# A recommendation model in one kernel: chunks of 1, 3, 4, 4 and 4 tiles, the first in plain fp32, and the scores at the end of a step

### What is the reference?

```
target  = item_table[item_id] + gelu(ln(item_emb @ mm_w + mm_b))
seq_emb = item_table[item_seq]                                  # 50 rows for each batch row
x       = concat([t, seq_emb, t - seq_emb, t * seq_emb])
scores  = where(item_seq == 0, -1e9, relu(x @ aw1 + ab1) @ aw2 + ab2)
hist    = softmax(scores) @ seq_emb
sparse  = stack([like, view, item_id_feat, img_feat, hist])     # 5 fields of 128
w       = sigmoid(relu(mean(sparse) @ se_w1 + se_b1) @ se_w2 + se_b2)
se      = sparse * w
bil     = [(se[i] @ bil_W[i]) * se[j] for i < j]                # 10 of 128
dnn_in  = concat([se, bil])                                     # 1920
xc = dnn_in
for i in range(2):
    xc = dnn_in * (xc @ cross_K[i] + cross_bias[i]) + xc
h = gelu(ln(xc @ w1 + b1)); h = gelu(ln(h @ w2 + b2))
out = sigmoid(h @ w3 + b3)
```

### Which lines change?

The tiles go in chunks of 1, 3, 4, 4 and 4. The opening makes one tile's features and writes them straight into X0. The first chunk takes each product as one fp32 matmul, with the weights where they were loaded; the ring of loaded blocks has five places instead of three, and in later chunks the rest of a block is written over the block itself. Three tiles' groups are laid into the first chunk's steps. A group's scores move from after the step's second block to its end, and VectorE and ScalarE take them up (softmax_max, exps) in the step after; the hidden layer gets a tile of its own for its maximum, and its two-column score region a semaphore of its own. Splits, x_lo and the fc work are set in another order in a step.

```diff
-TILES = (4, 4, 4, 4)
+TILES = (1, 3, 4, 4, 4)
...
+WRING = 5
...
 GROUP_STEPS = {
     4: [[1 + 6 * j + g for g in range(NG)] for j in range(4)],
+    3: [[1 + 8 * j + g + g // 3 for g in range(NG)] for j in range(3)],
...
-        raw = sb("raw", [P, RING, KG * P])
+        raw, Wl = sb_twice("raw", [P, WRING, KG * P], F32, F32R)
         Wh = sb("Wh", [P, RING, KG * P], F32R)
-        Wl = sb("Wl", [P, RING, KG * P], F32R)
...
-        hidT = teT[:, 0, :]
+        hidT = sb("hidT", [P, SUB * P])
...
+        def tail_out(t, a, b):
+
+            if t < TILES[0]:
+                return X0[:, a:b, t * P:(t + 1) * P]
+            return dn[:, a:b, :]
...
-            for item in order:
+            for i, item in enumerate(order):
                 slot = raw_slot[item]
-                sp.wait_ge(raw_free, 1).then_inc(raw_free, -1)
+                old = order[i - WRING] if i >= WRING else ("none",)
+                if old[0] == "w" and old[1] < STREAM - 1:
+                    sp.wait_ge(plain_done, old[1] + 1)
+                elif old[0] == "w":
+                    sp.wait_ge(w_free, 1).then_inc(w_free, -1)
+                elif old[0] == "r":
+                    sp.wait_ge(r_free, 1).then_inc(r_free, -1)
...
+            def plain_products(layer, n, kg):
+                nb, w = span(0), (layer * FEATS + n) * UNITS + kg
+                out, slot = xps[:, n % BANKS, 0:nb], raw_slot["w", w]
+                if kg == 0:
+                    pe.wait_ge(bank_free, 1).then_inc(bank_free, -1)
+                pe.wait_ge(plain_landed[slot], DMA).then_inc(plain_landed[slot], -DMA)
+                for i in range(KG):
+                    k = kg * KG + i
+                    if n == 0:
+                        pe.wait_ge(x_ready, 1).then_inc(x_ready, -1)
+                    last = mm(out, raw[:, slot, i * P:(i + 1) * P], plain_x(layer, k, 0, nb), start=(k == 0), stop=(k == FEATS - 1))
+                    if i == 0 and w:
+                        last.then_inc(plain_done, 1)
+                if kg == UNITS - 1:
+                    last.then_inc(mm_done, 1)
+
+            def plain_w1():
+                T = TILES[0]
+                for k in range(FEATS):
+                    slot = raw_slot["w", BLOCKS + k]
+                    pe.wait_ge(plain_landed[slot], DMA).then_inc(plain_landed[slot], -DMA)
+                    pe.wait_ge(x_ready, 1).then_inc(x_ready, -1)
...
             def step(p):
                 T, k = p.fc, p.k
...
+                if p.open:
+                    hidden()
                 if p.lift is not None:
                     tail_turn(p.lift)
-                if p.open:
-                    hidden()
                 if p.grp:
                     transposes(*p.grp, 0)
 
                 products(p.chunk, p.layer, p.n, 1)
-                if p.open:
-                    score()
...
                 if p.lift is not None:
-                    tail_bilinear()
+                    tail_bilinear(p.lift)
+                if p.open:
+                    score()
...
             def w_lo(w):
                 rs, slot, n = raw_slot["w", w], split_slot(w), width(w)
                 dve.wait_ge(hi_done, 1).then_inc(hi_done, -1)
-                v.tensor_tensor(Wl[:, slot, 0:n], raw[:, rs, 0:n], Wh[:, slot, 0:n].bitcast(F32),
+                v.tensor_tensor(Wl[:, rs, 0:n], raw[:, rs, 0:n], Wh[:, slot, 0:n].bitcast(F32),
                                 ALU.subtract).then_inc(lo_done, 1)
...
             def unit(c, b):
-                if c * STREAM + b + 2 < TOTAL:
+                if STREAM <= c * STREAM + b + 2 < TOTAL:
                     w_lo(c * STREAM + b + 2)
...
                 if c and k == 0:
                     r_lo(c, FEATS - 1)
+                if prev:
+                    x_sum(c, prev[2])
+                if p.summed:
+                    softmax_max(*p.summed)
...
+                if p.open:
+                    hidden_max(p.open[0])
                 if p.summed:
                     history(*p.summed)
-                if p.open:
-                    hidden_max(p.open[0])
...
-                if p.open:
-                    softmax_max(*p.open)
```

More of the change, by code:

```diff
@@ L134, in sb, with sb_twice @@
             return ctx.enter_context(nc.sbuf_tensor(name, shape, dt))
+        def sb_twice(name, shape, first, second):
+            at = -(-nc.sbuf_base // 32) * 32
+            buffer = sb(name, shape, first)
+            assert nc.sbuf_base == at + 4 * shape[1] * shape[2]
+            return buffer, nc.alloc_sbuf_tensor_at(name + "_too", shape, second, offset=at)
         def ps(name, shape):
@@ L210, in h2, with pairs, g2T @@
             return h1[:, j, 0:H2]
-        def g2T(pair, k):
-            return h1[:, 2 * pair:2 * pair + 2, H2 + k * P:H2 + (k + 1) * P]
+        def pairs(T):
+            return [range(2 * q, min(2 * q + 2, T)) for q in range((T + 1) // 2)]
+        def g2T(js, k):
+            return h1[:, js[0]:js[-1] + 1, H2 + k * P:H2 + (k + 1) * P]
         logits = sb("logits", [P, ntiles])
@@ L259, in build @@
         dve_done = sem("dve_done")
-        raw_landed = [sem(f"raw_landed{i}") for i in range(RING)]
-        raw_free = sem("raw_free")
+        raw_landed = [sem(f"raw_landed{i}") for i in range(WRING)]
+        w_free = sem("w_free")
+        r_free = sem("r_free")
         split_free = sem("split_free")
@@ L265, in build @@
         x_ready = sem("x_ready")
+        plain_done = sem("plain_done")
+        plain_landed = [sem(f"plain_landed{i}") for i in range(WRING)]
         x0_free = sem("x0_free")
@@ L318, in build @@
         order = load_order()
-        raw_slot = {item: i % RING for i, item in enumerate(order)}
+        raw_slot = {item: i % WRING for i, item in enumerate(order)}
         TOTAL = CHUNKS * STREAM
@@ L462, in tail_bilinear @@
                 for i in range(4):
-                    last = mm(mps[:, i * P:(i + 1) * P], bil[:, i, :], dn[:, i, :], start=True, stop=True)
+                    last = mm(mps[:, i * P:(i + 1) * P], bil[:, i, :], tail_out(t, i, i + 1)[:, 0, :], start=True, stop=True)
                 last.then_inc(m_ready, 1)
+            def plain_products(layer, n, kg):
[19 more added lines that the diff above has]
+                    pe.wait_ge(x_ready, 1).then_inc(x_ready, -1)
+                    for j in range(T):
+                        if k == 0:
+                            pe.wait_ge(bank_free, 1).then_inc(bank_free, -1)
+                        for a, b in ((0, H1),) if k < FEATS - 1 else ((0, H2), (H2, H1)):
+                            last = mm(xps[:, j, a:b], plain_x(0, k, j * P, (j + 1) * P), raw[:, slot, a:b],
+                                      start=(k == 0), stop=(k == FEATS - 1 and b == H1))
+                            if j == 0 and a == 0:
+                                last.then_inc(plain_done, 1)
+                last.then_inc(mm_done, 2)
+                for j in range(T, BANKS):
+                    pe.wait_ge(bank_free, 1).then_inc(bank_free, -1)
             def products(c, layer, n, kg):
+                if c == 0:
+                    return plain_products(layer, n, kg)
                 Xh, Xl = (X0h, X0l) if layer == 0 else (X1h, X1l)
@@ L484, in products @@
                         m0.then_inc(split_free, 1)
-                        if c and layer == 0 and n == 0 and kg == 0:
+                        if layer == 0 and n == 0 and kg == 0:
                             m1.then_inc(x0_free, 1)
+                        m2.then_inc(w_free, 1)
                 if kg == UNITS - 1:
@@ L490, in w1_products @@
             def w1_products(c):
+                if c == 0:
+                    return plain_w1()
                 T = TILES[c]
+                assert T > 1
                 tiles = [b for b in (0, 1, 3, 2) if b < T]
@@ L512, in w1_products @@
                                 m2.then_inc(mm_done, 1)
+                        if b == 1:
+                            m0.then_inc(w_free, 1)
                 m2.then_inc(mm_done, 1)
@@ L533, in fc_w2, with fc_turn2 @@
                 last.then_inc(fmm_ready, 1)
-            def fc_turn2(pair, bank=FCB):
+            def fc_turn2(js, bank=FCB):
                 pe.wait_ge(h2n_ready, 1).then_inc(h2n_ready, -1)
@@ L539, in fc_turn2 @@
                 for k in range(H2 // P):
-                    for i in range(2):
-                        at = (2 * k + i) * P
-                        last = nc.tensor.transpose(xps[:, bank, at:at + P], h2(2 * pair + i)[:, k * P:(k + 1) * P], ident[:])
+                    for i, j in enumerate(js):
+                        at = (len(js) * k + i) * P
+                        last = nc.tensor.transpose(xps[:, bank, at:at + P], h2(j)[:, k * P:(k + 1) * P], ident[:])
                 last.then_inc(fT_ready, 1)
             def fc_w3(T):
-                pe.wait_ge(g_ready, T // 2).then_inc(g_ready, -(T // 2))
+                pe.wait_ge(g_ready, len(pairs(T))).then_inc(g_ready, -len(pairs(T)))
```

(118 more changed lines are left out.)

84 lines of the change are left out of this document (34 added, 50 removed).

### What does the profiler show before the change?

The page is one execution under the profiler, slowest core; times in us unless marked ns, Lnnn a source line. Parts: engine busy times, 40 slices in busy tenths (PEclk is TensorE's granted clock), DMA queues, the critical chain, the costliest instruction groups (busy, mean ns, idle before and its releaser), DMA issues. The chain is left out here.

```text
span 2284.5 us, 34313 instructions
## 1 busy us (share of the span) xinstructions
PE 1986.7 (87%) x9609; PEld 1537.8 (67%) x9609; DVE 1317.1 (58%) x2531; ACT 895.5 (39%) x1950; POOL 866.3 (38%) x854
## 2 busy tenths in 40 slices
PE   2666649999899989999999989899899989999995
PEld 1344337777677767677776767777677767888884
DVE  3455545666666645566666646566666645445543
ACT  1443423444443235544444235644434233322222
POOL 7777774754646102555546101556530000000000
PEclk6666669999999999999999999999999999999997
DMA  4211113333323442233324352233322352233320
GB/s 137 63 53 51 50 55 101 118 112 100 115 88 109 122 144 81 90 116 106 108 90 121 111 153 75 90 115 111 102 84 81 97 149 84 87 98 99 98 89 5
DMA packets 124363, 220.40 MB, mean 96 GB/s; under 512 B 22272, under 2 KB 50704, under 8 KB 124048
## 3 DMA queue, kind: packets, MB, share of 16 engines
q1 hardware_dynamic: 69440, 148.69, 21.1%
q0 software_dynamic: 27136, 55.63, 8.3%
q10 hardware_dynamic: 27600, 13.90, 2.2%
HBM read 205.27 MB, written 12.85 MB: 95 GB/s over the span
## 5 line engine op out<-in xcount | busy, mean ns | idle before, releaser
L375 POOL DMA_INDIRECT e<-in_item_table,idx_all x800 | 817.2, 1021 | 808.1 <-POOLq L393 585.4
L1014 DVE TENSOR_TENSOR Wl<-raw,Wh 128x640 fp32r<-128x640 f32 (+1 forms) x420 | 338.5, 806 | 343.4 <-DVEq L1013 343.2
L713 ACT ACTIVATE Wh<-raw 128x640 fp32r<-128x640 f32 (+1 forms) x420 | 303.5, 723 | 571.5 <-ACTq L712 570.5
L480 PE MATMUL xps<-X0h,Wh 128*128 128x512 f32 x900 | 369.9, 411 | 17.0 <-PEq L478 17.0
L480 PE MATMUL xps<-X1h,Wh 128*128 128x512 f32 x900 | 366.2, 407 | 6.4 <-PEq L474 6.4
L482 PE MATMUL xps<-X0h,Wl 128*128 128x512 f32 x900 | 356.9, 397 | 0.0
L481 PE MATMUL xps<-X1l,Wh 128*128 128x512 f32 x900 | 356.8, 396 | 0.0
L482 PE MATMUL xps<-X1h,Wl 128*128 128x512 f32 x900 | 356.7, 396 | 0.0
L481 PE MATMUL xps<-X0l,Wh 128*128 128x512 f32 x900 | 355.8, 395 | 0.0
L660 ACT ACTIVATE eT<-aps 128x640 f32<-128x640 f32 x160 | 112.9, 705 | 461.9 <-ACTq L656 459.4
L680 ACT ACTIVATE e<-e,pw 128x128 f32<-128x128 f32 x800 | 248.6, 388 | 15.6 <-ACTq L127 15.6
(11 more groups left out here) (134 smaller groups left out, 2144.1 us busy)
## 6 DMA issues: line engine op xcount, KB each, us to landing
raw<-in_cross_K SPq DMA_DIRECT2D x360, 320.0 KB
raw<-in_w SPq DMA_DIRECT2D x60, 256.0 KB
e<-in_item_table,idx_all POOLq DMA_INDIRECT x800
dnn_scratch<-dn ACTq DMA_DIRECT2D x12, 960.0 KB
raw<-dnn_scratch SPq DMA_DIRECT2D x45, 256.0 KB
dn<-in_embT SPq DMA_DIRECT2D x1, 1024.0 KB, 5.1
img_scratch<-dn ACTq DMA_DIRECT2D x1, 1024.0 KB, 5.4
S<-img_scratch ACTq DMA_DIRECT2D x16, 64.0 KB, 2.6
```

The costliest lines, as they stand in the source:

```text
L375: nc.gpsimd.indirect_dma_start(out=dst, out_offset=None, in_=table, in_offset=bass.IndirectOffsetOnAxis(ap=idx_all[:, t, s:s + 1], axis=0) ...
L480: m0 = mm(out, wh, Xh[:, k, 0:nb], start=(k == 0), stop=False)
L713: af(Wh[:, split_slot(w), 0:n], raw[:, rs, 0:n], ACT.Copy).then_inc(hi_done, 1)
L1014: v.tensor_tensor(Wl[:, slot, 0:n], raw[:, rs, 0:n], Wh[:, slot, 0:n].bitcast(F32), ALU.subtract).then_inc(lo_done, 1)
```

### What were the times without the change?

| what | value |
|---|---|
| median of 3 runs | 2292.17 us (2290.3 to 2296.72) |
| the profiled execution's own time | 2286.61 us |
| span of its trace | 2284.5 us |
| TensorE busy | 1986.7 us (87%) |
| VectorE busy | 1317.1 us (58%) |
| ScalarE busy | 895.5 us (39%) |
| GpSimd busy | 866.3 us (38%) |
| DMA | 220.40 MB, mean 96 GB/s |

### What happened to the run time?

The kernel now needs 2.5% more time.

The changed kernel takes 2351.94 us (median of 9 runs, 2345.68 to 2364.29) against 2296.38 us for the kernel before (10 runs): a ratio of 1.025, interval 1.0226 to 1.0274. It is slower by 56 us.

What follows compares the result with a forecast made beforehand. The prediction took GpSimd's gathers to bound the opening and TensorE the rest. A 97 us gain less 36 lost in chunk one gave 61; 30 from the scores made 91, so 2292 - 91 = 2201; predicted 2200 us, range 2145 to 2250.

Steps and rivals of the forecast that it cites:

- The early start: Opening: three tiles of 53 gathers leave it, about 200 us, so cross products begin near 134 us instead of 334.50.
- The first chunk's end: First chunk: last group not before about 300 us, then seven steps and w1 stage; ends near 370, 36 later than the opening did.
- The products: First chunk: 450 fp32 products cost about 100 us; three-tile chunk: 1350 products shrink from 0.23 us to about 0.17.
- The 97 us forecast for the three-tile chunk: Second chunk, with three tiles: gains 77 us from smaller products, 10 from w1, some 10 from fully connected layers.
- The 30 us of the scores: Step order: scores at the step's end remove most of 56.3 us of hidden-maximum waits; 30 counted, as weight splits may be delayed.
- The stated way to fail: First chunk: staying at 0.65 clock, 33 MB of weights colliding with gathers; 90 us more, ending near 460, total 2292.

### Why was the prediction wrong?

It forecast 2200 us, 91 us faster; the kernel took 2351.94 us against 2296.38, 56 us slower.

**The main cause.** The one-tile chunk costs far more than the three-tile chunk gives back. Opening and first chunk together end at 423.0 us, where the four-tile opening ended at 334.5: 88.5 us lost. The three-tile chunk is 480.4 us long where the first four-tile chunk took 503.6: 23 us won. With the new order inside a step and the new ring, but chunks of 4, 4, 4 and 4, the kernel took 2295.07 us against 2295.24 before, so the whole loss comes with the new chunks. TensorE is busy for 221 of the first chunk's 297 us and for 399 of the three-tile chunk's 480. In the first chunk 53 of the 76 idle us stand ahead of attention's products, in steps that became too short to hide attention; in the three-tile chunk it is about half of the 81, and the rest stands ahead of weights and features. By an estimate from these times, without its idle 76 us the first chunk would still have cost 221 us for the 209 by which the opening became shorter.

**The early start was right.** The first cross product was forecast at 134 us, three tiles' gathers earlier, and came at 125.7.

**The first chunk's end was put near 370 us, with the gathers as its limit; it came at 423, and the gathers were not the limit.** This is the step that failed: the pace of the gathers was taken for that of the chunk, and the chain behind them was not added up. The gathers themselves kept to the forecast: the chunk's last group was to be there at about 300 us, and GpSimd began its last gather at 296.8. But TensorE came to that group only at 331.4, and the seven steps and the w1 stage behind it took 92 us where 70 were forecast. With half the rows of its three tiles gathered, GpSimd did 67 us less and the chunk's steps took 255.0 us, as with all of them (254.7). What held them, as the trace shows it, is attention's chain: scores, maximum, exponentials, 3.0 us of weighing, sum, gate, and the copy queued behind it run in turn on VectorE and ScalarE. The products of one step take TensorE 3.43 us here, so it catches up with that chain and stands, 9.0 to 9.8 us behind the gate of each of the three tiles, which is half of the 56 idle us of these steps. Leaving the weighing out for the seven tiles whose attention rides in the first two chunks took 24 us from these steps, so that part is shown; the rest of the 56 is read from the trace alone. The w1 stage took 42.6 us with TensorE busy for 22.8. The last feature was written by 381.6 us, so the 13.9 us of waits that the trace shows in this stage after that are for weight blocks; the queue that issues the loads stood for 25.2 us until a product freed a place in the ring. No run tried this apart.

**The products were sized right, in part by luck.** The first chunk's fp32 products take about 0.23 us each (fifteen, shown as thirty records, in 3.43 us), 103 us in all, where about 100 were forecast. The forecast took 0.22 us each from products of two columns, and gave no reason why 128 columns should cost no more. A w1 product of 512 columns shows as two records of about 0.43 us where an fp32r matmul of as many columns takes 0.23, 3.8 times as long. The Trainium skill (FP8 and Floating Point Precision, TensorE Precision Notes) gives true fp32 four passes through the array; these records agree. The three-tile products start every 0.174 us, against the forecast 0.17, and TensorE's busy time in that chunk fell by 72 us.

**The 97 us forecast for the three-tile chunk became 23.** They were counted from smaller products (77), a smaller w1 stage (10) and less fully connected work (10), as if nothing but TensorE set the chunk's time. The busy time went, and idle time rose from 33 to 81 us: four tiles' attention rode in shorter steps, and in the w1 stage TensorE stood 15.7 us for split weights, for 4.4 before. With chunks of 1, 4, 4, 4 and 3, where no attention rides in the last, that chunk took 293.7 us in place of 369.2, a gain of 75, and the whole 2304.74 us. The weights were split there as well, so splitting them alone was not what filled the gap; but no next chunk's features were loaded and split beside them either, and what share of the idle time is theirs stays open. Leaving out the weighing took 17 us from the three-tile chunk in its first place. The kernel with that chunk last also moved one tile's attention from the split chunks into the first, for 32 us there, so its 47 us over the changed kernel are not the three-tile chunk's alone.

**The 30 us of the scores were 0.** Of 56.3 us of waits ahead of the scores 30 were counted as gained by moving the scores to the end of a step. With the old chunks and the new order that wait went, and one of 51.2 us appeared ahead of the transposes. The exponentials and the weighing, formerly spread over two steps, now stand in one piece ahead of ScalarE's first copy. Placing that copy ahead of them was worse still, 2506.55 us: VectorE's wait for weighed rows grew from 15.7 to 41.0 us in the three-tile chunk, and TensorE's wait for split weights, over the chunks that carry attention, from 21 to 114 us. With the order put back in the new chunks the kernel took 2404.08 us, so the new order helps there or at least does no harm; how much is left open, since the fully connected work was not put back with it.

Summed up: the forecast was 91 us faster; 53 us were missed in the first chunk, 74 in the three-tile chunk and 30 at the scores, which turns it into 66 us slower; the later chunks and the end add 8, and the profiled executions differ by 73.6.

**The stated way to fail** was the first chunk ending at 460 us through a low clock and collisions of loads and gathers. The end was late, but its steps ran at a granted clock of 0.89, and halving the gathers changed nothing.

### What carries over to other kernels?

When work that rides between matmuls moves into shorter steps, add up its chain over all the engines for one step, not only its slowest engine: it must fit in the step, or the matmul time saved comes back as idle time. A smaller chunk pays more where nothing rides in it (75 us in the last place, 23 in the second), though here even that left the kernel at 2304.74 us, no faster than before. A wait that a new order removes must be looked for at the next semaphore of the same chain before it is counted as gained.

### What was not expected of the hardware?

A short stand cost more than its length. After the wait of 9.41 us in the first chunk the granted clock was 0.50 at first, and the next ten fp32 products (twenty records) took 3.83 us, where ten take 2.50 at a granted clock of 1.00. After the stand of 5.7 us ahead of the first four-tile chunk the granted clock was 0.50 for 5.3 us, the 1.2 GHz level, and the matmuls began every 0.43 us in place of 0.23. With the copy placed first, where TensorE stood most, the granted clock of the three-tile chunk was 0.91 against 0.95, and its busy time grew by 15 us for the same matmuls.
